# The order of the convolution's twelve offsets: interleaved by phase, or outer shifts first for x_hi and last for x_lo

### Which function is being tuned?

```python
def _L0(x, c, weight, c_weight, bias):          # weight (128, 32, 9), 4 groups
    out = lax.conv_general_dilated(x, weight, window_strides=(1,), padding=[(4, 4)],
                                   dimension_numbers=('NCH', 'OIH', 'NCH'), feature_group_count=4)
    return out + jnp.einsum('nd,od->no', c, c_weight)[:, :, None] + bias[None, :, None]

def _L1(x, embedding, W0, b0, W1, b1, W2, b2, weight, bias_k):   # weight (8, 128, 128, 1)
    h = jax.nn.gelu(embedding @ W0 + b0, approximate=False)
    h = jax.nn.gelu(h @ W1 + b1, approximate=False)
    att = jax.nn.softmax(h @ W2 + b2, axis=-1)
    agg_w = jnp.einsum('bk,koi->boi', att, weight[..., 0])
    return jnp.einsum('boi,bih->boh', agg_w, x) + (att @ bias_k)[:, :, None]

x = x + _L0(x, cond_128, ...)
x = x + _L1(x, cond_128, ...)
```

### What was edited?

The twelve offsets are taken in another order. Before, both passes go phase by phase: 0, 4, 8, 1, 5, 9, 2, 6, 10, 3, 7, 11. After, x_hi goes 0, 8, 1, 9, 2, 10, 3, 11, 4, 5, 6, 7, and x_lo goes 4, 5, 6, 7, 0, 8, 1, 9, 2, 10, 3, 11. In sample 0 the waits for the phases of x_hi move to the steps that first want them: from 6, 12 and 18 to 4, 8 and 12.

```diff
-OFFSETS = (0, 4, 8, 1, 5, 9, 2, 6, 10, 3, 7, 11)
+OUTER, INNER = (0, 8, 1, 9, 2, 10, 3, 11), (4, 5, 6, 7)
...
-                if g == 0 and i in (6, 12) and is_sample(s, 0):
-                    pe.wait_ge(x_first_phase, i // 6 + 1)
-                if g == 0 and i == 18 and is_sample(s, 0):
+                if g == 0 and i in (4, 8) and is_sample(s, 0):
+                    pe.wait_ge(x_first_phase, i // 4 + 1)
+                if g == 0 and i == 12 and is_sample(s, 0):
                     pe.wait_ge(x_hi_made, 1)
                 if g == 0 and i == 2 * M:
                     pe.wait_ge(x_lo_made, done(s))
                 if i < 2 * M:
-                    m, w, xx = OFFSETS[i // 2], (cw_hi, cw_lo)[i % 2], x_hi
+                    m, w, xx = (OUTER + INNER)[i // 2], (cw_hi, cw_lo)[i % 2], x_hi
                 else:
-                    m, w, xx = OFFSETS[i - 2 * M], cw_hi, x_lo
+                    m, w, xx = (INNER + OUTER)[i - 2 * M], cw_hi, x_lo
```

### What did one profiled run look like?

The page is one execution under the profiler, slowest core; times in us unless marked ns, Lnnn a source line. Parts: engine busy times, 40 slices in busy tenths (PEclk is TensorE's granted clock), DMA queues, the critical chain, the costliest instruction groups (busy, mean ns, idle before and its releaser), DMA issues.

```text
span 732.7 us, 29222 instructions
## 1 busy us (share of the span) xinstructions
PE 724.6 (99%) x12417; PEld 687.9 (94%) x12417; DVE 413.2 (56%) x411; ACT 545.1 (74%) x458; POOL 494.0 (67%) x592
## 2 busy tenths in 40 slices
PE   8999999999999999999999999999999999999996
PEld 6899999999999999999999999999999999999996
DVE  5875656645646546546546546456456455465443
ACT  6867778778777777777777777787787777777743
POOL 2899999877777786675665665665765755756740
PEclk9999999999999999999999999999999999999999
DMA  6537676787677777778777877766776776776546
GB/s 222 191 122 268 227 265 231 236 285 243 226 258 252 248 279 247 253 253 280 258 269 262 282 240 238 267 243 234 264 254 226 260 260 225 253 260 234 188 153 238
DMA packets 66551, 177.56 MB, mean 242 GB/s; under 512 B 7437, under 2 KB 50008, under 8 KB 50264
## 3 DMA queue, kind: packets, MB, share of 16 engines
q1 hardware_dynamic: 66002, 176.93, 70.8%
q10 hardware_dynamic: 518, 0.17, 0.1%
HBM read 101.57 MB, written 75.50 MB: 242 GB/s over the span
## 4 chain that ended last, share of the span: by engine, by line
PE 99%; DVE 0%; ACT 0%; DVEq 0%; issue 0%
PE ps L429 72%; PE ps L460 25%; PE ps L337 0%; PE ps L395 0%; PE ps L347 0%; ACT x_hi L512 0%; PE ps L384 0%; PE ps L372 0%; DVE x_in L704 0%; DVEq L71 0%; ACT cw_lo L552 0%; DVE y_hi L616 0%; DVE wt_hi L618 0%; DVE wt_lo L620 0%; PE ps L389 0%
## 5 line engine op out<-in xcount | busy, mean ns | idle before, releaser
L429 PE MATMUL ps<-x_hi,cw_lo 32*128 32x512 f32 x3072 | 400.1, 389 | 0.0
L429 PE MATMUL ps<-x_hi,cw_hi 32*128 32x512 f32 x3072 | 399.7, 389 | 0.5 <-ACT x_hi L512 0.5
L612 DVE TENSOR_TENSOR y_lo<-ps,y_hi 128x512 fp32r<-128x512 f32 x256 | 158.9, 682 | 298.2 <-ACT y_hi L521 298.2
L429 PE MATMUL ps<-x_lo,cw_hi 32*128 32x512 f32 x3072 | 279.1, 388 | 0.0
L508 ACT ACTIVATE x_ph<-x_in 128x2176 f32<-128x2176 f32 x63 | 267.0, 4240 | 0.0
L429 PEld LDWEIGHTS ps<-x_lo,cw_hi 32*128 32x128 f32 x3072 | 235.3, 183 | 9.7 <-issue 0.8
L460 PE MATMUL ps<-y_hi,mix_rep 32*128 32x512 f32 x2048 | 218.3, 388 | 0.0
L429 PEld LDWEIGHTS ps<-x_hi,cw_hi 32*128 32x128 f32 x3072 | 203.3, 183 | 9.2 <-issue 0.7
L429 PEld LDWEIGHTS ps<-x_hi,cw_lo 32*128 32x128 f32 x3072 | 202.1, 183 | 8.3 <-issue 0.2
L521 ACT ACTIVATE y_hi<-ps 128x512 fp32r<-128x512 f32 x256 | 132.3, 602 | 95.0 <-PE ps L429 95.0
L534 ACT ACTIVATE z_out<-ps,par 128x1024 f32<-128x1024 f32 x124 | 143.9, 1218 | 78.8 <-PE ps L460 78.8
(11 more groups left out here) (79 smaller groups left out, 89.6 us busy)
## 6 DMA issues: line engine op xcount, KB each, us to landing
x_in<-in_x_dram SPq DMA_DIRECT2D x64, 1024.0 KB, 6.5
out_dram<-z_out SPq DMA_DIRECT2D x63, 1024.0 KB, 4.9
mix_rep<-mix_dram SPq DMA_DIRECT2D x256, 128.0 KB, 2.7
mix_dram<-mix_parts SPq DMA_DIRECT2D x64, 128.0 KB, 5.0
out_dram<-x_in SPq DMA_DIRECT2D x2, 512.0 KB, 3.9
z_out<-in_L_cond_weight_dram SPq DMA_DIRECT2D x1, 512.0 KB, 4.2
cw_nat<-in_L_cond_weight_dram SPq DMA_DIRECT2D x1, 144.0 KB, 2.2
w_sb<-in_L_cond_W_dram ACTq DMA_DIRECT2D x2, 64.0 KB, 4.8
```

The source lines that it names most:

```text
L429: mm = pe.matmul(y_at(s)[:, g, :], w[rows, m, :], x_at(xx[buf(s)], rows, m), start=i == 0, stop=i == CONV - 1)
L612: nc.vector.tensor_tensor(y_lo[s[1]][:, g, :], y_at(s)[:, g, :], y_hi[s[1]][:, g, :].bitcast(F32), ALU.subtract).then_inc(y_lo_made, 1)
```

### How fast was the old version?

| | |
|---|---|
| time, median of 3 runs | 737.66 us (735.39 to 737.72) |
| the profiled execution's own time | 734.82 us |
| its span | 732.7 us |
| TensorE matmuls, busy | 724.6 us (99%) |
| TensorE weight loads, busy | 687.9 us (94%) |
| ScalarE / GpSimd / VectorE, busy | 545.1 / 494.0 / 413.2 us |
| chain that ended last | PE 99%: convolution (L429) 72%, second layer (L460) 25% |
| mean granted clock of TensorE | 0.998 |

### What did the forecast say?

The prediction took TensorE to bound the kernel. Zero for the middle plus 0.4 us (0.05%) at sample 0 gave 736.8 us from the earlier mean or 738.1 from the median of record; it took 737.4 us, range 735.0 to 739.2.

### Did it help?

About level: a run takes 0.37% less time than it did.

| | before | after |
|---|---|---|
| time, median of 17 runs each | 737.11 us (735.39 to 741.22) | 734.62 us (731.80 to 737.62) |
| ratio after / before | | 0.9963, 95% interval 0.9951 to 0.9975 |
| the profiled execution's own time | 734.82 us | 736.31 us |
| its span | 732.7 us | 734.3 us |
| TensorE matmuls, busy | 724.6 us | 724.5 us |

The kernel became faster by 0.37%, about 2.7 us. The profiled execution of after is one of its slower ones, and is longer than that of before: what it lost lies at its start and in one wait at 144 us, what the change gave lies in the rest of the middle.

What follows compares the result with a forecast made beforehand.

Steps and rivals of the forecast that it cites:

- TensorE bounds the kernel: Long middle: TensorE busy throughout at clock 1.00, four matmuls per 0.231 us; 64 samples of 48 steps are 710 us.
- the term zero for the middle of the kernel: Middle: same matmuls, weight loads and 512-element reads, no TensorE wait seen, so order alone changes nothing: zero.
- one way in which it could be wrong: Middle, 36 convolution steps: row groups' addresses read together, 231 to 233 ns, 4.6 us lost; slower by over 0.3%: 0.07.
- added 0.4 us: Sample 0: x_hi phases wanted at steps 4, 8, 12, so TensorE meets ScalarE's conversions; step 12 0.37 us late.

### Why was the prediction wrong?

The main cause of the measured outcome: the order in which the matmuls read x at its twelve starting places sets TensorE's pace in every sample, and the new order is a little quicker. A sample in the middle took 11.093 us before and 11.047 us after, at the same granted clock of 1.00. With 62 such samples that is 2.9 us, against the 2.7 us that the ratio of 0.9963 stands for. The time ended 0.37% lower, where 0.05% more was forecast, and 734.62 us lies just below the range's lower end of 735.0.

- That TensorE bounds the kernel, and that its pace in the middle is the time, was right: 11.09 us by 64 samples is 710 us, and a change of 1 ns in a step's 231 was the whole result.
- The step that failed was the term zero for the middle of the kernel: the same matmuls, the same weight loads and no wait, "so nothing there can be won or lost by order alone". It measured -0.046 us a sample, -2.9 us in all. The busy share of 99% and the lack of waits were taken to mean that a step costs what it costs. But it cost 231.1 ns where 226.7 ns were possible, and that excess was never asked after. With every read of x made from one start, weights and their order kept, all steps took 226.7 ns and the kernel 725.87 us. With the weights alone in the new order and x read in the old, a sample stayed at 11.093 us. So the excess is a matter of where and in what succession x is read.
- Where the gain shows was not to be guessed either. Two thirds of it, 0.031 of 0.046 us a sample, lie in the 12 steps of the second layer, whose code is the same: they took 2.730 us instead of 2.761, and its y_hi matmuls went from a median of 389 to 384 ns. What stands ahead carries over. With the new order for x_hi alone a sample took 11.020 us, and the unchanged steps behind it got shorter too; with the new order for x_lo alone it took 11.054 us. The two don't add, and the better half alone would have been worth more in the middle than the whole.
- The prediction named one way in which it could be wrong: the order reaches the pace through the addresses that the four row groups read together, and costs 2 ns more for each of the convolution's 36 steps. The addresses were the right mechanism, but the sign was the other one and the size smaller: about 1 ns less for each of all 48 steps, 2.9 us gained and not 4.6 us lost. That the groups matter to one another is what the traces speak against. In the new kernel the four groups' matmuls of a step started within 12 ns before the late matrix at 144 us, and spread over 92 ns behind it, and the samples on both sides took the same 11.047 us.
- The prediction added 0.4 us because the new order wants the phases of sample 0's x sooner than ScalarE has converted them. That term was not put to a clean test. In the profiled execution of the new kernel x came late, TensorE idled 1.50 us, its clock fell to 1.2 GHz, and at 0.43 us a step it never met the conversions. With the new order for x_hi alone, which has the new waits, the first small layer began 5.51 us after the first matmul of sample 0; with that for x_lo alone, which has the old waits, 5.45 us; in both the clock was at its lower level for a part of that.
- A slow start needs no new wait: with only the weights reordered the granted clock was 0.91 over the first 20 us, after 1.5 us of idling. Whether the change makes it more frequent is not settled. The whole run's granted clock had a median of 0.996 over the new kernel's 17 executions, 0.995 and 0.997 with the new order for x_hi or x_lo alone, and 0.998 over the 17 executions of the kernel before that were timed beside those two.
- Part of the gain was given back in that execution: one wait for a sample's matrix at 144 us and the uneven samples about it, 1.3 us. Such waits are in the traces of all five kernels whose samples took 11.060 us or less, and in none of the three at 11.093 or 11.094; so a faster TensorE seems to run into the next limit there. How often they come in the timed runs isn't known.

The Trainium skill, in "TensorE: Matmul & The Clock Gate", section "Wait — 56ns, not 53.3ns?", gives a start-to-start time of N / 2.4 GHz + 2.5 ns for back-to-back matmuls, 215.7 ns for 512 columns. The traces here, with four row groups at work and a weight load ahead of each matmul, show 226.7 ns a step on a row group when x is read from one start, and steps from 224 to 241 ns with twelve starts. The Trainium skill's page "SBUF — State Buffer", section "Operand start alignment", says that an fp32 operand may start at any multiple of 4 bytes, and that this is about what is allowed and not about speed; every start here obeys it, and a sample took 10.880 us with one start and 11.093 us with the twelve, 1.9% apart.

Open: the rule. Which starts cost, how much is carried on and for how long, wasn't found; only that the pattern of a kernel is the same in every sample and follows from where its reads start. Why a start should cost at all isn't known either. No order was tried beyond the old one, the new one, and the new one for x_hi or for x_lo alone.

### What carries over to other kernels?

A bounding engine that is busy 99% of the time may still run below its best pace: divide a long stretch by its instructions, compare the result with the shortest interval that repeats in the same trace, and ask what differs. On TensorE one such difference is where the moving operand (here x) starts; replacing all starts by one gives a wrong output, but the same number of matmuls and loads, and so prices it in a single trace. And judge a reordering by the whole period, since its effect may show in unchanged instructions behind it.

### What did the runs show of the hardware?

- With the weights loaded before each matmul of 32 rows by 512 columns of fp32, a row group's step took 226.7 ns when all its reads had one start, and 230 to 231 ns with twelve starts within four phases 2176 bytes apart and shifted by 0, 64 or 128 bytes.
- The excess is a fixed pattern. It repeats to the nanosecond from sample to sample, on both buffers of x, and it was the same in two kernels that load their weights in different orders: 11.093 us. It outlasts its cause: behind the convolution the eight y_hi steps of the second layer took 1.850 us in the kernel before and 1.813 with one start for x, the four y_lo steps behind them 0.911 and 0.907. It is each row group's own: groups started within 12 ns or spread over 92 ns took the same 11.047 us.
- It is not the change of start that costs. The second layer's reads of y_hi at four places 2048 bytes apart took 226.7 ns a step where x had one start, and six steps from one place 2176 bytes into x took 229 to 238 ns in all but one of them, which took 225.
- At the start, a first x that came later made TensorE idle for 1.5 us instead of 0.5, and its clock then ran at the lower of its two levels, 1.2 GHz, to about 15 us. With its later first matmul the profiled execution was then 3.5 us behind the kernel before, more than the change is worth.
